# The last stage of a graph network kernel: TensorE's sums over gathered rows placed ahead of its turns back

### What does this kernel compute?

```python
def _sage_conv(x, src, dst, W_self, W_neigh, b):
    msgs = x[src]
    summed = jax.ops.segment_sum(msgs, dst, num_segments=N_NODES)
    deg = jax.ops.segment_sum(jnp.ones((src.shape[0],), x.dtype), dst, num_segments=N_NODES)
    h_neigh = jnp.where(deg[:, None] > 0, summed / jnp.maximum(deg, 1.0)[:, None], 0.0)
    return x @ W_self + h_neigh @ W_neigh + b

h = jax.nn.relu(_sage_conv(x, src, dst, W_self1, W_neigh1, b1))   # N x 256
out = _sage_conv(h, src, dst, W_self2, W_neigh2, b2)              # N x 128
x = x + out
```

### What does the change do?

On TensorE's part of a step, the block of the sums (psN) stands directly behind the turns forward (psO), and the turns back (psX) stand between the sums and the long products (psY). The other engines' programs are as they were.

```diff
                             for b in range(2):
                                 done = turn(psO, b, lambda j: ho[r][0:SUB + 1, j, 128 * b:128 * (b + 1)])
                             done.then_inc(s_O, 1)
+                        if n < G:
+                            pe.wait_ge(s_rlo, k + 1)
+                            pe.wait_ge(s_prep, k + 1)
+                            wait(pe, s_nlo, k)
+                            for b in range(2):
+                                done = add_split_windows(win, psN, b, rhi[r], rlo[r], ones_at[r], 128 * b, True)
+                            done.then_inc(s_N, 1)
                         if 2 <= n <= G + 1:
                             pe.wait_ge(s_yt, k - 1)
                             wait(pe, s_os, k - 3)
...
                             done.then_inc(s_X, 1)
-                        if n < G:
-                            pe.wait_ge(s_rlo, k + 1)
-                            pe.wait_ge(s_prep, k + 1)
-                            wait(pe, s_nlo, k)
-                            for b in range(2):
-                                done = add_split_windows(win, psN, b, rhi[r], rlo[r], ones_at[r], 128 * b, True)
-                            done.then_inc(s_N, 1)
                         if 1 <= n <= G:
                             pe.wait_ge(s_tlo, k)
                             pe.wait_ge(s_nlo, k)
```

### What did one profiled run look like?

One profiled execution on the slowest core, in us unless ns is written; L12 is line 12 of the kernel. 1 busy time (PEld: TensorE's weight loads), 2 busy tenths in 40 slices (PEclk: granted clock), 3 DMA queues, 4 the chain that ended last, 5 costly groups with the idle time before them and its releaser, 6 DMA issues. The chain is left out here.

```text
span 4918.2 us, 115950 instructions
## 1 busy us (share of the span) xinstructions
PE 4649.8 (95%) x32062; PEld 4275.6 (87%) x32062; DVE 4345.1 (88%) x14325; ACT 3271.4 (67%) x5415; POOL 3307.2 (67%) x2849
## 2 busy tenths in 40 slices
PE   0899999999989999999999799999997999999996
PEld 0799999999878888888888799999996888888885
DVE  6899999999879999999999788888886888888885
ACT  0799999999867777777777344444445666666664
POOL 3777777777566666666665688888875777677773
PEclk9999999999989999999999899999998999999998
DMA  0455555555477777777776566666667888888884
GB/s 22 124 152 150 152 150 150 153 149 153 133 182 192 191 192 192 190 192 194 192 191 178 142 191 191 191 190 192 192 184 187 224 225 224 224 224 226 225 224 129
DMA packets 561576, 880.25 MB, mean 179 GB/s; under 512 B 265432, under 2 KB 274836, under 8 KB 561494
## 3 DMA queue, kind: packets, MB, share of 16 engines
q1 hardware_dynamic: 309902, 720.94, 51.3%
q0 software_dynamic: 250752, 158.40, 15.5%
q10 hardware_dynamic: 840, 0.01, 0.0%
HBM read 644.92 MB, written 308.00 MB: 194 GB/s over the span
## 5 line engine op out<-in xcount | busy, mean ns | idle before, releaser
L463 POOL DMA_INDIRECT rows<-h_rows,p4e_indices x600 | 802.8, 1338 | 369.0 <-DVE p4e_indices L1145 233.3
L463 POOL DMA_INDIRECT rows<-in_x_dram,idx_ring x600 | 825.9, 1376 | 324.1 <-POOL idx_ring L459 169.1
L463 POOL DMA_INDIRECT rows<-h_rows,idx_ring x600 | 799.1, 1332 | 324.6 <-POOL idx_ring L459 168.4
L463 POOL DMA_INDIRECT rows<-x_rows,p3e_indices x600 | 766.1, 1277 | 231.6 <-issue 161.2
L411 ACT ACTIVATE act_f<-bank,b_col 128x500 f32<-128x500 f32 x800 | 537.6, 672 | 293.5 <-PE bank L395 293.4
L411 ACT ACTIVATE ahi<-bank,b_col 128x500 fp32r<-128x500 f32 x800 | 539.6, 675 | 0.0
L1042 ACT ACTIVATE p3e_h<-bank 125x1024 f32<-125x1024 f32 x200 | 204.7, 1024 | 475.9 <-PE bank L395 473.5
L393 PE MATMUL bank<-tlo,w_hi 128*128 128x500 f32 x1200 | 506.6, 422 | 1.4 <-ACT ahi L411 1.4
L394 PE MATMUL bank<-thi,w_lo 128*128 128x500 f32 x1200 | 468.2, 390 | 0.0
L395 PE MATMUL bank<-thi,w_hi 128*128 128x500 f32 x1200 | 468.1, 390 | 0.0
L393 PE MATMUL bank<-w_lo,ahi 128*125 128x256 f32 x1600 | 451.0, 282 | 0.0
(11 more groups left out here) (222 smaller groups left out, 16137.8 us busy)
## 6 DMA issues: line engine op xcount, KB each, us to landing
h_rows<-p1e_h SPq DMA_DIRECT2D x200, 448.0 KB
p2e_h<-h_rows SPq DMA_DIRECT2D x200, 448.0 KB
h_rows<-p3e_h SPq DMA_DIRECT2D x200, 448.0 KB
p4e_h<-h_rows SPq DMA_DIRECT2D x200, 448.0 KB
x_rows<-p2e_x SPq DMA_DIRECT2D x200, 227.5 KB
p3e_x<-x_rows SPq DMA_DIRECT2D x200, 227.5 KB
p4e_x<-x_rows SPq DMA_DIRECT2D x200, 227.5 KB
p1e_x<-in_x_dram SPq DMA_DIRECT2D x200, 224.0 KB
```

The source lines that it names most:

```text
L463: nc.gpsimd.indirect_dma_start(out=rows[q][P, w, 0:width], out_offset=None, in_=table, in_offset=bass.IndirectOffsetOnAxis(ap=ring[q_idx][ ...
```

### How fast was the old version?

| | before |
|---|---|
| median time | 4919.53 us (4916.25 to 4921.64, 3 runs) |
| profiled execution: time / span | 4919.94 us / 4918.2 us |
| whole span, busy: PE, DVE, ACT, POOL | 95%, 88%, 67%, 67% |
| 4300 to 4500 us, in the last stage, busy us of 200: PE, DVE, ACT, POOL | 199.42, 176.05, 132.45, 141.14 |
| the same stretch: granted TensorE clock, share of the DMA engines | 1.00, 0.87 |

### What was expected?

The prediction took TensorE to bound the kernel before and a 6.20 us ring of waits after; 0.42 to 0.44 us more per step, times 197, gave 4919.5 + 85 = 5005 us, range 4970 to 5025.

### Faster or slower?

The edit cost 3.4% of the run time.

| | before | after |
|---|---|---|
| median time | 4920.0 us (4916.25 to 4921.64) | 5085.82 us (5084.04 to 5089.83, 4 runs) |
| ratio | | 1.0339, 95% interval 1.0321 to 1.0357 |
| mean step of the last stage | 5.75 us | 6.61 us |

The kernel is 165.8 us slower. The mean step is worked out from the trace, as the mean distance between the starts of the output additions of successive groups; 166 of the 200 steps count in it, those in which every instruction is recorded. 0.86 us more in each of about 197 steps is 169 us: the whole change lies in the steady steps of the last stage. The first output addition starts at 3740.3 us before and at 3739.9 us after, so the stages ahead of it took the same time.

The account below looks back on a forecast made before the run.

Parts of the forecast that it names:

- a ring of waits: Last stage: sums, turns back, VectorE's output addition, picks, low parts, then next sums; not binding before, 6.20 us after.
- TensorE bounds the kernel before, back to back: Last stage, old order: the chain of waits is TensorE back to back, a step repeating after 5.78 us.
- TensorE waits about 0.45 us in front of the sums: New order: turns forward end at 4302.34, bank pair frees at 4302.78; matters little alone, but VectorE idles only 0.63 us.
- The sums, the turns back and two hand-overs: TensorE's part of the ring: 1.52 us sums, 0.61 us turns back, about 0.1 us hand-overs estimated from gaps.
- VectorE from the start of the addition to the end of the low part: VectorE's part of the ring, from output addition at 4304.53 to the low part's end at 8.50: 3.97 us.
- A step of 6.20 against 5.78 us, times 197: Last stage's steady steps: each 0.42 to 0.44 us longer, times 197, adds 85 us.
- The way in which it might have ended not slower: VectorE's 3.97 us shrink by 0.4 us or more through fewer bank meetings with TensorE; kernel stays at 4920 us.

### Why was the prediction right in direction and too small?

The prediction said: putting the sums ahead of the turns back closes a ring of waits, 6.20 us long, that did not bind before; a step grows by 0.43 us, and the kernel comes to 5005 us, within 4970 to 5025. Measured were 5085.82 us. The direction and the mechanism held. The size was half of the true one, and the range missed.

The main cause is this ring. The sums of a group now run first, then the turns back, and VectorE's output addition waits for these; behind the addition, in VectorE's order, stand the small copies, the picks (three comparisons, L1154, that make the one-hot windows of the sums), the low part of the rows and the low part of the sums, and only that last one frees the bank pair for the next sums. In the changed kernel the sums began 0.146 to 0.148 us after the end of that low part in every step. The ring fills every step: from the end of the low part to the start of the next addition it takes 2.29 us (sums, turns back, hand-overs), and from there to the end of the next low part 4.32 us, together 6.61 us, which is the mean step. Before, a step took 5.75 us, and TensorE was busy for 199.42 of 200 us. With TensorE's new order kept and only VectorE's addition moved behind the low part, the kernel took 4928.55 us: 157 of the 166 us come and go with the place of the addition. That move also takes the addition out of a second ring, over two steps (below), so it does not part the two rings. This run does: with the turns back moved 1.40 us further behind the sums, a step at the full clock took 8.06 us on average, the whole 1.40 us more, and the kernel 5481.68 us, its lower clock included.

Point by point:

- TensorE bounds the kernel before, back to back: only nearly. The profile models the ends of the products, so 199.42 busy us of 200 hide short waits; the starts show them. VectorE's low part ended at 4302.78 us, and the sums began 0.15 us behind it:

```profile
4302.93 0.32 PE L444 MATMUL bank<-p4e_ones_at,p4e_rhi 125*128 125x168 f32 x1
```

  In 189 of 194 steps of the kernel before they began 0.145 to 0.147 us after the end of the low part, as in the changed kernel, where they wait for it. They began 0.18 us on average after the start of the last turn back, where in the other five steps, in which that low part had ended earlier, it was 0.03 us. So TensorE already waited about 0.15 us a step, and a ring over two steps (turns forward, low part of the tiles, output addition, picks, low parts, sums, long products) was already tight, at 2 x 5.75 = 11.5 us.
- In the new order TensorE waits about 0.45 us in front of the sums, which alone would matter little if VectorE ran ahead: half right. The new order puts the turns back into this ring over two steps as well, between the sums and the long products. With the addition made not to need the fresh turns back, steps alternated between 5.54 and 6.91 us, 6.22 on average, against 5.75 before, and the kernel took 5035.42 us (18 steps took 8.4 to 8.5 us, in part at TensorE's lower clock, and bring the mean to 6.35). It did not show in the changed kernel because there the ring over one step is longer; but it is no small thing by itself.
- The sums, the turns back and two hand-overs, 1.52 + 0.61 + 0.1 = 2.23 us: they took 2.29 us, close only because two errors partly cancel. The sums and the turns back took 2.01 us: the 0.61 us read for the turns back held part of the wait for the low part, and they took 0.48. The hand-overs took 0.27 us: 0.15 from the low part to the sums, and 0.13 on average from the turns back to the addition. In 92 of 193 steps VectorE's sequencer had register work and waits to do after the turns back had ended, and the addition began up to 0.24 us after them (4413.38 to 4413.62) instead of 0.02 to 0.03.
- VectorE from the start of the addition to the end of the low part, 3.97 us: this is the step of the prediction that failed. It took 4.32 us on average, as the durations were taken from a phase that the change itself shifts. GpSimd's gathers are released by the sums (a gather after an idle stretch mostly started 1.02 us after their end), the picks by the turns back. Before, both could come at the same time, the first pick at 4305.46 us and the gather at 4305.49, and the picks ran in the first part of a gather. Now the sums end half a microsecond before the turns back, the gather starts 0.4 to 0.7 us before the first pick in 166 of 186 steps, and in most steps one of the three picks starts in the part of the gather in which it is held until the gather ends: 0.67 to 0.68 us instead of 0.30.
- A step of 6.20 against 5.78 us, times 197: the measured pair without holds is 2.29 + 3.98 = 6.27 and 5.75 us, 102 us instead of 85 (3.98 us is the median with the gathers released later, when few picks were held). The holds add 4.32 - 3.98 = 0.34 us a step, 67 us. Together 169 us, against 166 measured.
- The way in which it might have ended not slower was that VectorE's work shrinks in the new phase. It grew.

That the holds cost what they seem to is shown by one run: with the gathers released half a microsecond later, and everything else as changed, 40 instead of 174 of 588 picks took over 400 ns, and the kernel took 5034.52 us, 51 us less. Two kernels without gathers in the stage had no pick over 310 ns, but their times, 5123.88 us in the new order and 5116.63 us in the old, were set by the stores of the output and say nothing more.

Put together: of 166 us, about 100 are the bare ring and about 65 the gathers' hold on VectorE inside it. The ring had been found; the hold stood at nothing in the forecast.

### What carries over to other kernels?

When work is moved forward on the busiest engine, look for what it is now ahead of: list, for each buffer with a single copy, the way from the instruction that fills it to the one that frees it, and see whether the moved work or its neighbours now lie in that way; here one addition in the middle of another engine's in-order program closed it, and moving that addition to the end opened it again. Durations read from the trace of before hold only in the phase in which they were measured: where GpSimd issues gathers and VectorE runs short instructions beside them, the sum needs a second value, the one with the hold. And an opened ring gives back only what the next one leaves: look for the one over two steps before counting the gain. A busy share of 199.42 us in 200 does not show that nothing else binds: set the start of the work that waits beside the end of what it waits for, here 0.15 us apart in 189 of 194 steps before the change.

### What did the runs show of the hardware?

**A gather holds some VectorE instructions, and only in its later part.** A gather on GpSimd mostly spans 1.27 us. Over the six kernels with gathers, 3,528 picks (125 x 168, one input in SBUF, 0.30 us) were set against the gather that started last before them. None of the 1,453 that started less than 0.5 us after the gather's start was held, and 74 of the 130 that started 0.5 to 0.6 us after it. All of the 361 that started 0.6 to 0.8 us after it were. Each of the 435 held picks ended 0.04 to 0.05 us after the gather's end. The 125 x 3 copies behaved alike (up to 0.65 us instead of 0.16). The `scalar_tensor_tensor` for the low part of the rows, with two inputs in SBUF, was never held: 0.47 to 0.48 us nearly always and at most 0.51, wherever it started. The Trainium skill, page "SBUF — State Buffer", section "SBUF: two separate sides", says that a VectorE instruction in a two-port mode and a GpSimd instruction need the same pair of ports, that this pair is an exclusive lock, and that the one that starts first has it for its whole instruction while the other is blocked fully. The traces agree with the full block: the held picks waited for the gather's end. They differ in that a pick that began in the first half microsecond of a gather was not blocked. That the ports are what held the picks is not shown by any run here.

**TensorE's clock fell in short stretches in the middle of steady work.** With the addition one step later, TensorE was busy for 177.03 us of 200 and the granted clock was 0.98; in the changed kernel it was busy for less, 169.94, at 1.00. The idle time lies differently: in the step looked at, TensorE waited 1.46 us in front of the sums with the addition one step later, where in the changed kernel two steps in a row had 1.14 and 0.92 us. With the turns back in the middle of the long products the mean clock was 0.90. In the low stretches the long products started 0.42 us apart, in the others 0.23. The Trainium skill, page "TensorE: Matmul & The Clock Gate", section "Part 1: The HAM clock gate", says that the throttle of this clock has two settings only, half rate and full rate; the products' 0.42 against 0.23 us agree. Which idle stretch brings the clock down is not shown by these runs.
